# Layer 0 of a graph network: picking destination rows with two float32r products, and moving the one-hot rows, the row loads and the square root to other engines

## The edit

- The one-hot matrix of a block is made by ScalarE in three instructions: Abs(row number of the key minus row number of the window) for each half, then one Relu(1 - that) over all 1,024 columns, written as float32r. VectorE's two comparisons are gone.
- ScalarE copies the window to float32r (the high part), VectorE subtracts that from the window (the low part), and TensorE adds the two products of 256 columns per tile in PSUM, in place of two float32 products of 128 columns.
- SyncE loads the 126 rows of a window by a plain DMA whose first row is read into a register; the 2 rows of the types are loaded once. GpSimd's gather of the window is gone.
- The square root is a power of one half on GpSimd, between the fourth and the fifth gather of the next block; ScalarE's Sqrt is gone.
- The segment sums use PSUM banks 1 and 7 in place of 5 and 7, since the picked rows lie in banks 4 and 5.

```diff
+        picked = psum[:, 4 * 512:6 * 512].rearrange("p (t f) -> p t f", t=4)
...
+        def sp_window(e, k, table, w, layers):
+            r = k % RING_W
+            if layers:
+                e.wait_ge(g.addend_pe, 2 * (layers * NBLK + max(k - RING_W + 1, 0)))
+            elif k >= RING_W:
+                e.wait_ge(g.win_low, k - RING_W + 1)
+            first = e.value_load(win_first[0:1, k:k + 1], min_val=0, max_val=N - WIN)
+            e.dma_start(win[r][0:WIN, 0:w], table[bass.ds(first, WIN), :]).then_inc(g.d_win[r], 16)
...
             for n in range(NBLK + 3):
                 next(positions, None)
                 if n < NBLK:
-                    pool_window(e, n, dst_win, 2 * D, 0)
                     if n >= RING:
                         e.wait_ge(g.gs_used, n - RING + 1)
                         e.wait_ge(g.dist_ready, n - RING + 1)
-                    pool_gather_block(e, GS, 3 * D, n, src0, src_tix, g.d_gs)
+                    for t in range(TPB):
+                        if t == TPB // 2 and n:
+                            pool_w_distances(e, n - 1)
+                        pool_gather(e, GS[n % RING][:, t, :], src0, src_tix[:, n * TPB + t:n * TPB + t + 1], g.d_gs[n % RING])
+                if n == NBLK:
+                    pool_w_distances(e, n - 1)
+
+        def pool_w_distances(e, k):
+            d2 = small[k % 2][:, 1, 0:TPB]
+            if k == 0:
+                e.wait_ge(g.l0_prep, 2)
+            e.wait_ge(g.squares, 2 * k + 2)
+            e.tensor_tensor(d2, d2, half_row, ALU.pow).then_inc(g.dist_ready, 1)
...
+        def act_w_parts(e, k):
+            s, r = k % 2, k % RING_W
+            if k >= 2:
+                e.wait_ge(g.q_pe, 2 * (k - 1))
+            e.wait_ge(g.d_win[r], 16 * turns(k, RING_W) + 16)
+            e.activation(win_parts[s][:, 0, :], win[r], ACT.Copy).then_inc(g.win_high, 1)
+            for hf in range(2):
+                e.wait_ge(g.picks_pe, 2 * k + hf + 1)
+                e.activation(pick_w[s][:, 4 * hf:4 * hf + 4, :], bank[2][:, :].rearrange("p (t f) -> p t f", t=4), ACT.Abs,
+                             bias=minus_node[:, k:k + 1]).then_inc(g.pick_ready, 1)
+            e.wait_ge(g.pick_ready, 2 * k + 2)
+            e.activation(pick_w[s][:, :, :], pick_w[s][:, :, :], ACT.Relu, bias=1.0, scale=-1.0).then_inc(g.pick_made, 1)
...
-                if b1:
-                    d2 = small[s1][:, 1, 0:TPB]
-                    e.wait_ge(g.squares, 2 * i1 + 2)
-                    e.activation(d2, d2, ACT.Sqrt).then_inc(g.dist_ready, 1)
                 if b0:
+                    act_w_parts(e, i0)
                     e.wait_ge(g.decay_pe, i0 + 1)
...
             e.wait_ge(g.addend_pe, 2 * k + hf + 1)
             e.tensor_tensor(K_, K_, b4(0), ALU.add).then_inc(g.addend_used, 1)
-            e.wait_ge(g.m_pe, 2 * k + hf + 1)
-            e.tensor_tensor(M_, M_, b4(4), ALU.subtract).then_inc(g.m_used, 1)
+            e.wait_ge(g.q_pe, 2 * k + hf + 1)
+            e.tensor_tensor(M_, M_, picked[:, :, D:2 * D], ALU.subtract).then_inc(g.m_used, 1)
             e.wait_ge(g.addend_used, 2 * k + hf + 1)
-            e.wait_ge(g.q_pe, 2 * k + hf + 1)
-            e.tensor_tensor(K_, K_, b4(1), ALU.mult).then_inc(g.q_used, 1)
+            e.tensor_tensor(K_, K_, picked[:, :, 0:D], ALU.mult).then_inc(g.q_used, 1)
+
+        def dve_w_low(e, k):
+            e.wait_ge(g.win_high, k + 1)
+            to = win_parts[k % 2]
+            e.tensor_tensor(to[:, 1, :], win[k % RING_W], to[:, 0, :], ALU.subtract).then_inc(g.win_low, 1)
...
-                if b0:
-                    dve_pick(e, i0, 0, 0)
-                    dve_pick(e, i0, 1, 0)
...
                     e.tensor_tensor(lg, eu, t1, ALU.subtract).then_inc(g.logits_ready, 1)
+                if b0:
+                    dve_w_low(e, i0)
...
-            e.wait_ge(g.d_win[r], 16 * turns(k, RING_W))
-            e.wait_ge(g.pick_ready, at + 1)
+            e.wait_ge(g.win_low, k + 1)
+            e.wait_ge(g.pick_made, k + 1)
             if at:
+                e.wait_ge(g.m_used, at)
                 e.wait_ge(g.q_used, at)
             for t in range(4):
-                q_ = e.matmul(bank[1][:, t * P:(t + 1) * P], pick[s][:, 4 * hf + t, :], win[r][:, 0:D], start=True, stop=True)
-            q_.then_inc(g.q_pe, 1)
-            if at:
-                e.wait_ge(g.m_used, at)
-            for t in range(4):
-                m_ = e.matmul(bank[4][:, t * P:(t + 1) * P], pick[s][:, 4 * hf + t, :], win[r][:, D:2 * D], start=True, stop=True)
-            m_.then_inc(g.m_pe, 1)
+                for part in range(2):
+                    rows = e.matmul(picked[:, t, :], pick_w[s][:, 4 * hf + t, :], win_parts[s][:, part, :], start=(part == 0), stop=(part == 1))
+            rows.then_inc(g.q_pe, 1)
```

More of the change, by code:

```diff
@@ L212, in __init__ @@
         self.picks_pe = sem("picks_pe")
+        self.pick_made, self.win_high, self.win_low = self.m_pe, self.decay_dve, self.gd_used
         self.pick_ready = sem("pick_ready")
@@ L400, in program @@
         g = Signals(lambda name: ctx.enter_context(nc.semaphore(name)))
-        bank = [ctx.enter_context(nc.psum_tensor(f"bank{i}", [P, 512], F32)) for i in range(8)]
+        psum = ctx.enter_context(nc.psum_tensor("psum", [P, 8 * 512], F32))
+        bank = [psum[:, i * 512:(i + 1) * 512] for i in range(8)]
+        picked = psum[:, 4 * 512:6 * 512].rearrange("p (t f) -> p t f", t=4)
         src0 = dram("src_table0", [NET * N, 3 * D])
@@ L433, in program @@
         win_node = sb("win_node", [P, NBLK])
-        win_ix = sb("win_ix", [P, NBLK], I32)
         is_node = sb("is_node", [P, 1])
@@ L499, in program @@
         add_ix = [sb(f"add_ix{s}", [P, TPB], I32) for s in range(RING_IX)]
+        base_w = nc.sbuf_base
         weights0 = sb("weights0", [P, 14 * D])
@@ L530, in program, with part_buffers @@
         chain_row = sb("chain_row", [P, TT])
+        win_first = We3[0:1, 0:NBLK].bitcast(I32)
         first_row = src_tix[:, 0:TT].bitcast(F32)
         last_row = dst_tix[:, 0:TT].bitcast(F32)
-        win_rows = small[1][:, :, :].rearrange("p k f -> p (k f)")[:, 0:NBLK]
+        def part_buffers(name, base, at, n, shape):
+            size = int(np.prod(shape[1:]))
+            return [nc.alloc_sbuf_tensor_at(f"{name}{i}", shape, F32R, offset=base + 4 * (at + i * size)) for i in range(n)]
+        pick_w = part_buffers("pick_w", base_b, RING_W * 2 * D, 2, [P, TPB, P])
+        win_parts = part_buffers("win_parts", base_w, 0, 2, [P, 2, 2 * D])
+        minus_node = weights0[:, 8 * D:8 * D + NBLK]
+        half_row = weights0[:, 8 * D + NBLK:8 * D + NBLK + TPB]
         keys_i = arena_a[:, 0:5 * TC * P].bitcast(I32).rearrange("p (k c f) -> p k c f", k=5, c=TC)
@@ L683, in program @@
         B3 = words(C_, 7300, [P, 3, NB * D], BF16)
-        def part_buffers(name, base, at, n, shape):
-            size = int(np.prod(shape[1:]))
-            return [nc.alloc_sbuf_tensor_at(f"{name}{i}", shape, F32R, offset=base + 4 * (at + i * size)) for i in range(n)]
         RING_M = 3
@@ L913, in sp_load_window_keys, with sp_window_types @@
             e.dma_start(hlt[s], dst_hl[:, key_slice(k)]).then_inc(g.d_hlt[s], 16)
+        def sp_window(e, k, table, w, layers):
[6 more added lines that the diff above has]
+            e.dma_start(win[r][0:WIN, 0:w], table[bass.ds(first, WIN), :]).then_inc(g.d_win[r], 16)
+        def sp_window_types(e, table, w):
+            for r in range(RING_W):
+                e.dma_start(win[r][WIN:P, 0:w], table[N:N + NET, :]).then_inc(g.d_win[r], 16)
         def sp_positions(e, near):
@@ L938, in sp_l0_windows @@
                 e.dma_start(bias_col[t * H:(t + 1) * H, :], col(a["L0_gnn_bd2"])).then_inc(g.d_dec, 16)
+            sp_window_types(e, dst_win, 2 * D)
             positions = sp_positions(e, True)
@@ L943, in sp_l0_windows @@
                     if j < NBLK:
+                        sp_window(e, j, dst_win, 2 * D, 0)
                         sp_load_window_keys(e, j, 0)
@@ L1038, in sp_l2_windows @@
             e.wait_ge(g.d_tab, 96)
+            e.wait_ge(g.d_zero, 224)
+            sp_window_types(e, tab2b, D)
             for n in range(NBLK + 3):
@@ L1041, in sp_l2_windows @@
                     if j < NBLK:
+                        sp_window(e, j, tab2b, D, 1)
                         sp_load_window_keys(e, j, 1)
@@ L1151, in pool_gather_block @@
                 pool_gather(e, ring[r][:, t, 0:w], table, ix[:, c_:c_ + 1], sems[r])
[L1153 to L1157, removed]
         def pool_positions(e, near):
@@ L1213, in pool_l2_windows @@
             for n in range(NBLK):
-                pool_window(e, n, tab2b, D, 1)
                 if n >= RING:
@@ L1310, in act_prologue, with act_sums @@
                 e.activation(stage_w[:, D:2 * D], Hn[:, b, :], ACT.Identity, scale=stat[:, 4, b:b + 1]).then_inc(g.stage_act, 1)
-        def act_sums(e, k, w, pair, layers, stored):
-            s, bk = k % 2, (5, 7)[pair % 2]
```

(46 more changed lines are left out.)

## The computation

```
Q = (x @ Wq); K = (x @ Wk); V = (x @ Wv)
q_dst = Q[dst] + rel_q[edge_type]
k_src = K[src] + rel_k[edge_type] + (time_emb @ Wt + bt)
v_src = V[src] + rel_v[edge_type]
euclid = sum(q_dst * k_src, per head of 16) / sqrt(16)
decay = exp(decay_scale * tanh(relu(dec_in @ Wd1 + bd1) @ Wd2 + bd2))
man_dist = norm(m[src] - m[dst])          # m: x put on the ball
logits = alpha * euclid * decay + (1 - alpha) * (-hyp_beta * man_dist * decay)
attn = softmax of logits over the edges of one destination
agg = segment_sum(v_src * attn, dst)
```

## Baseline

| | |
|---|---|
| time, median of 3 | 4364.19 us (4360.85 to 4378.63) |
| the profiled execution | 4367.86 us, span 4366.1 us |
| PE, busy | 3344.0 us (77%) |
| DVE, busy | 3405.1 us (78%) |
| ACT, busy | 2175.5 us (50%) |
| POOL, busy | 1782.2 us (41%) |
| chain that ended last | PE 55%, DVE 28%, ACT 7%, issue 4%, DMA 3% |

### One profiled run, no edit

How to read it: one execution, slowest core, us unless ns; L and a number is a source line. 1 busy time by engine, 2 the same in 40 slices (tenths; PEclk the granted TensorE clock), 3 DMA queues, 4 the chain that set the end, 5 groups by cost and what they waited for, 6 DMA issues and landing times.

```text
span 4366.1 us, 89433 instructions
## 1 busy us (share of the span) xinstructions
PE 3344.0 (77%) x32857; PEld 2852.6 (65%) x32857; DVE 3405.1 (78%) x6726; ACT 2175.5 (50%) x6143; POOL 1782.2 (41%) x2178
## 2 busy tenths in 40 slices
PE   1488899979999814366655788859699999869995
PEld 1266566656666613366654677845699999769995
DVE  5589888878888743899977888767766666779997
ACT  2366666657777612588863566640222222234443
POOL 0366577757676440000002200000355555458883
PEclk7799999989999857687777889979899999989998
DMA  4666676767777510000002211114344444313331
GB/s 100 206 185 186 171 200 202 206 163 215 200 215 205 155 34 20 24 11 12 12 11 71 86 47 46 40 61 161 96 126 122 128 124 123 94 67 127 127 127 67
DMA packets 448930, 498.82 MB, mean 114 GB/s; under 512 B 179856, under 2 KB 385302, under 8 KB 448351
## 3 DMA queue, kind: packets, MB, share of 16 engines
q1 hardware_dynamic: 389487, 315.43, 24.7%
q0 software_dynamic: 58992, 177.50, 13.9%
HBM read 381.92 MB, written 110.84 MB: 113 GB/s over the span
## 4 chain that ended last, share of the span: by engine, by line
PE 55%; DVE 28%; ACT 7%; issue 4%; DMA 3%; SPq 2%; POOL 1%; DVEq 0%; ACTq 0%; POOLq 0%
PE bank L3627 5%; PE bank L2358 4%; PE bank L3643 4%; PE bank L3578 4%; PE bank L3576 4%; PE bank L2364 3%; PE bank L2369 3%; PE bank L2930 2%; PE bank L3543 2%; PE bank L2349 2%; ACT arena_c L2893 2%; PE bank L3602 2%; DVE arena_a L3123 2%; PE bank L2340 2%; DVE arena_b L1782 2%
## 5 line engine op out<-in xcount | busy, mean ns | idle before, releaser
L1145 POOL DMA_INDIRECT arena_a<-src_table,src_tix x808 | 775.1, 959 | 357.2 <-issue 228.2
L3347 POOL TENSOR_SCALAR node_hot<-arena_c 128x128 fp32r<-128x128 f32 x575 | 365.6, 647 | 904.6 <-DVE arena_c L3235 568.4
L3365 DVE SCALAR_TENSOR_TENSOR msg_parts<-bank,msg_parts 128x512 fp32r<-128x512 f32 (+2 forms) x644 | 425.1, 660 | 259.8 <-ACT msg_parts L3514 226.8
L3514 ACT ACTIVATE msg_parts<-bank 128x512 fp32r<-128x512 f32 (+2 forms) x325 | 186.2, 573 | 520.6 <-PE bank L3578 520.6
L3065 POOL TENSOR_SCALAR node_hot_dst<-arena_c 128x128 fp32r<-128x128 f32 x587 | 382.2, 667 | 124.0 <-DVE arena_c L3469 67.9
L2930 PE MATMUL bank<-arena_a,arena_c 128*128 128x150 f32 x1800 | 289.4, 331 | 173.3 <-ACT arena_c L2896 173.3
L3576 PE MATMUL bank<-arena_c,arena_a 128*128 128x128 bf16 x3675 | 406.4, 220 | 0.0
L3578 PE MATMUL bank<-arena_c,arena_a 128*128 128x128 bf16 x3675 | 406.4, 220 | 0.0
L2930 PEld LDWEIGHTS bank<-arena_a,arena_c 128*128 128x128 f32 x1800 | 283.8, 225 | 176.5 <-ACT arena_c L2896 176.5
L3055 POOL TENSOR_SCALAR arena_a<-arena_a,arena_c 128x2500 bf16<-128x2500 bf16 x8 | 60.0, 7502 | 709.3 <-DMA arena_a<-bucket_lists 709.3
L3574 PE MATMUL bank<-src_tix,arena_a 128*128 128x128 bf16 x1225 | 272.4, 222 | 70.9 <-DVE arena_a L3251 37.1
(11 more groups left out here) (588 smaller groups left out, 10116.8 us busy)
## 6 DMA issues: line engine op xcount, KB each, us to landing
y_rows<-arena_c SPq DMA_DIRECT2D x101, 576.0 KB
arena_a<-bucket_rows SPq DMA_DIRECT2D x150, 384.0 KB
arena_a<-bucket_rows SPq DMA_DIRECT2D x50, 448.0 KB
arena_a<-bucket_lists SPq DMA_DIRECT2D x25, 896.0 KB
pair_counts<-arena_c SPq DMA_DIRECT2D x25, 800.0 KB
arena_a<-bucket_lists SPq DMA_DIRECT2D x25, 704.0 KB
arena_a<-src_table,src_tix POOLq DMA_INDIRECT x808
arena_c<-edge_attr SPq DMA_DIRECT2D x100, 128.0 KB
```

The source lines that it names most:

```text
L1145: e.indirect_dma_start(out_, None, table, bass.IndirectOffsetOnAxis(ap=idx, axis=0)).then_inc(sem, 16)
L3347: return e.tensor_scalar(node_hot[at % RING_M][:, i, :], iota_row, src_lo[:, b, 2 * k + j:2 * k + j + 1], None, ALU.is_equal)
L3365: e.scalar_tensor_tensor(out=to[:, 1, 0:nt, :], in0=bank[at % 4][:, 0:nt * P].rearrange("p (t f) -> p t f", f=P), scalar=0.0, in1=to[:, 0, ...
```

## Forecast, written ahead of the run

The prediction took a loop through GpSimd's power, gathers and VectorE's scores to bound layer 0: 6.6 + 0.7 + 3.75 + 3.2 = 14.2 us, +1.5 us over 101 blocks, some +155 us, so 4520 us, range 4410 to 4640 us.

## Timing with the edit

Run time went up by 10.2%.

The changed kernel takes 4808.76 us (median; 4802.73 to 4814.81) against 4363.46 us before, a ratio of 1.1016 with a 95% interval of 1.1003 to 1.103. It is slower, by some 445 us, and outside the predicted range of 4410 to 4640 us.

The account below looks back on a forecast made before the run.

Parts of the forecast that it names:

- a loop between GpSimd's gathers and VectorE's scores: Layer 0's loop: gathers five to eight wait for the previous block's squares, scores for all eight gathers; 14.2 us per iteration.
- The first term: Layer 0's loop, from a block's first score instruction to its last square: 6.6 us.
- the estimate of 0.7 us: Layer 0's loop: the power on GpSimd with its semaphores, about 0.7 us by estimate.
- The landing: Layer 0's loop: the last gather from issue to landing, at least the 3.2 us of a smaller one.
- The other outcome: Layer 0's loop: gathers land early, GpSimd's 10.5 us set the pace, time about 4220 us; faster given 0.11.
- the stall: Layer 0's loop before the change: a single stall that stays, about 0.2 us taken off the 12.86 us.
- its second loop: End of layer 0's iteration: ScalarE's one-hot rows to TensorE's products, near 12 us, no gain to cover the loss.
- VectorE sets the pace: Layer 0's loop before the change: VectorE bounds an iteration of 11.92 us undisturbed, 12.86 us with disturbances.

## Looking back

### Why the prediction failed on size and was right on direction

- **The main cause was named, and it is shown.** The prediction said that the power ties a loop between GpSimd's gathers and VectorE's scores. The square root, as a power on GpSimd, was put between the fourth and the fifth gather of the next block. GpSimd runs its instructions in order, so those four gathers wait for the squares of the block before; VectorE's scores wait for the gathers, and the squares for the scores. That closes a loop of 17.27 us per block in a stage that took 12.96 us; over 100 steps this is 431.5 of the 441.5 us between the two profiled spans. With only this one move made in the kernel before, it took 4794.9 us in one execution (4370.4 us before on the same chip): 424 of the 445 us. With only the power moved behind the eighth gather, the changed kernel fell from 4808.8 to 4468.2 us. The Trainium skill, "PSUM — Partial Sum Buffer", section "Engine vs sequencer instructions", says that GpSimd's queue is strictly first in, first out; the trace agrees, with gathers that need nothing from the power standing behind its 5.07 us wait.
- **The step that failed is the size of three terms.** The prediction summed 14.2 us per block: 6.6 from first score to last square, 0.7 for the power with its semaphores, 3.75 for three gather steps, at least 3.2 for the landing of the last gather (from its issue to VectorE's first use of it). Means over 57 blocks between 500 and 1500 us are 6.76, 1.85, 4.22 and 4.77 us, 17.60 in all. The first term, read from engine rows, held. The power on 128 x 8 numbers takes 1.66 us, 1.85 us with the gap behind it; no row stood behind the estimate of 0.7 us. The landing was a lower bound, from a smaller gather, and went into the sum as if it were the value; 1.6 of the 3.4 missing us are that. Over the whole loop a step grew by 4.31 us (12.96 to 17.27) where the prediction had 1.5 us; times 101 blocks the difference is some 280 of the 289 us by which the forecast of 4520 us was short.
- **The bound should have shaped the range.** The landing could only be longer than written, and the power's 0.7 us had no measurement behind it, so the upper end of 4640 us was too near.
- **The other outcome was not added up right.** For gathers that land early the prediction gave 10.5 us per block and 4220 us. By its own figures 10.5 us against 12.66 us (12.86 us less the stall) would save 218 us, so some 4146 us, and its second loop near 12 us would have bound before that.
- **"VectorE sets the pace" is not what the chain near 1200 us shows.** In the iteration of the kernel before that ends with the comparison at 1209.62 us, the chain of waits runs through TensorE from 1198.97 to 1208.70 us; VectorE's own part in that step is one comparison, 0.76 of 11.92 us.
- **"A second loop near 12 us" was low too.** That path, over ScalarE's one-hot rows to TensorE's products, decides once the first loop is opened. With the power behind the eighth gather an iteration takes 13.5 us near 1200 us, against 11.92 us before, and the kernel is 98 us slower than the kernel before. With the rows made by VectorE again the time fell to 4436.6 us, by another 26 to 32 us.
- **Part of the rest was TensorE's clock.** With the power behind the eighth gather and the rows by VectorE, the granted clock was 0.79 between 1200 and 1300 us (1.00 before), and TensorE had instructions at 1.2 GHz behind each wait for the one-hot rows: the product that makes the edge term took 2.00 us there and 1.05 us elsewhere. With five products per block whose results nobody reads, put in those waits, the granted clock was 1.00 in that stretch and the time fell from 4436.6 to 4410.6 us. That the clock had fallen because the change made TensorE's products shorter is argued, not tested: the runs at the lower clock have the change's other parts too. The Trainium skill, "TensorE: Matmul & The Clock Gate", section "Part 1: The HAM clock gate (the "warmup" mystery)", says that the chip sets this clock by how busy TensorE has recently been; adding work and seeing the clock rise agrees with it.
- **What is left, 43 us, lies early in the loop.** With the added products GpSimd's eight gather steps and power of 1.68 us set 12.24 us per block near 1200 us, where the prediction put GpSimd at 10.5 us. Yet from 1000 us on this kernel takes 12.04 us per step, and the kernel before 12.03 us, so on average that floor costs nothing here. Between 200 and 600 us a step takes 14.89 us against 13.66 us, which over 25 steps is some 31 us, and 9.8 us more lie ahead of the first step. GpSimd waited for the squares in that stretch (78.1 us in 24 waits, the longest 21.5 us), and the granted clock was 0.90 to 0.93 between 300 and 600 us, against 0.97 to 1.00 before. What decides there no run tested.
- **Not settled:** why the last gather's landing varies from 3.73 to 5.54 us on average (medians 3.34 to 5.12 us). When the power was made 1.46 us shorter, the landing took back 0.56 us. No run took the other transfers away.

### What to carry to other kernels

Before an instruction is put into the queue of an engine that issues prefetches, follow its wait back to the data those prefetches bring. If the wait leads there, the prefetch is no longer ahead, whatever the number of buffers: here the ring had four buffers, and a cheap operation of 0.20 us in that place still left the kernel at 4724 us. Put it behind the last prefetch of the block (4468 us in the changed kernel), or leave it on an engine that issues none (4364 us, the kernel before), and sum the loop with measured durations; a term known only from below belongs to the range, not to the forecast.

### What had not been expected of the hardware

- A power on GpSimd over 128 x 8 float32 numbers took 1.66 us; a multiplication of the same size there took 0.20 us.
- Five useless float32 products per block (with one wait moved ahead of them) made the kernel 26 us faster, with a granted clock of 1.00 in place of 0.79 in the stretch shown.
- The time from the issue of the last gather to the first use was not fixed: 4.77 us with four gathers behind the power, 5.54 us with two, 5.33 us with the short instruction, and 3.73 us in the kernel with only the root moved.
